# Causal attention on one core: the scores of two heads in one call, and a new written-out order of the attention's calls on all engines

## The chip, the cores and the metric

One of the eight cores of a Trainium2 chip runs the whole program. The metric is the device time of one execution in microseconds (us), as the median of several runs.

## The reference

Two layers on x of 2 x 1024 x 512 in float32. The change touches the first attention alone; the rest is an NF4-quantized feed-forward part, a block-masked linear part and a mixture of low-rank experts. The attention, cut to what matters (H = 32 query heads, KV = 8 key/value heads, HD = 128, T = 1024):

```python
q, k, v = (layernorm(x) @ w for w in (wq, wk, wv))     # split into heads
q = q * cos + rotate_half(q) * sin                     # the same for k
k, v = repeat(k, 4), repeat(v, 4)                      # 4 query heads share one k and v
scores = q @ k.T / sqrt(HD)
scores = where(tril, scores, -inf)                     # causal mask
att = softmax(scores)
out = (att @ v) @ wo                                   # added to x
```

## The kernel before, in words

The program runs in phases with a barrier between them: a first norm, the attention, the feed-forward part, and the last two parts. The attention phase does a loop over the 8 key/value heads (`kv`), and in it over the 2 sequences (`b`): 16 batches. In the same time, other engines quantize pieces of the three feed-forward weights (`nf4_...`) for the next phase.

To keep float32 accuracy, every operand of a matmul is split into a rounded part `hi` and a rest `lo` (type float32r), and each product is three matmuls: hi*hi, hi*lo, lo*hi. ScalarE (ACT) makes the `hi` part with a copy, VectorE (DVE) or GpSimd (POOL) subtracts it to get `lo`.

In a batch, the 1024 tokens are 8 query tiles `t` of 128 rows, each with the 4 query heads of the group, and 4 quarters `m` of 256 tokens. TensorE (PE) works on these calls:

- `project(m, u)` (L656, matmuls L669 to L671): 24 matmuls of 256 columns from the quarter's x; u = 0 gives k and v, u = 1 and 2 the queries of two heads each. The result sits in one bank of PSUM until ACT's `leave(m, u)` (L968) has copied it out. Before that DVE multiplies it by the cosine (`turn_cos`); after it POOL multiplies the swapped copy by the sine and adds (`turn_sin` L516, line L521, then `turn_add`), ACT makes `hi` (`split_q`, `split_k`), and POOL makes `lo` (`split_q` L534, line L537).
- `score(t, r)` (L680): the scores of query tile t against all keys up to it, for head r. Heads r and r + 2 share PSUM banks, so a score waits until the exponent of head r of two heads before has read them. Up to 512 keys are one bank, more are two banks of half the keys each. The causal mask is added by PE itself: a bfloat16 matmul of the identity with a 128 x 128 mask (L698) between the first and the second of the three matmuls (L695, L700, L701) of the last bank.
- `turn_probs(t, j)` (L704, line L708): four 128 x 128 transposes of the exponentials, one for each head, into a ring of two banks. ACT and DVE split each into pT (`split_probs`).
- `weigh(t, j)` (L715, lines L85 to L87 of the helper `split3`): three matmuls of 512 columns, the values of key tile j weighed with pT, summed up in one bank over j. The first one of a tile (j = 0) waits until DVE's `scale_output` (L1245, line L1251) has emptied that bank of the tile before.
- `output(t)` (L726, also L85 to L87): 12 matmuls of 512 columns with wo.

DVE takes the row maximum of a score (`row_max`), ACT the exponent with the row sum (`exponent`), and DVE inverts the sums (`invert`, L1208). The inverses reach the layout of the output through memory: SyncE (SP) stores them (`store_inverse`, L391), and loads them back onto all partitions (`load_scale_row`, 256 KB, L398); `scale_output(t)` waits for that row. SP also loads x for the quarters (`load_x`, 1 MB, L369, which waits until the quarter of two before is projected), the next head's weights (`load_w_again`, only where b is 1, which waits for POOL's `split_w` of the piece before) and the nf4 pieces (`load_nf4_again`, `store_nf4`).

Each engine has its calls of a batch in an order written out by hand (one `batch` function for each: L458 SP, L594 POOL, L762 PE, L1033 ACT, L1311 DVE). An engine works its list strictly in this order, and a call whose semaphore isn't there yet holds up all calls behind it. Calls such as `bank_left`, `ring_left`, `y_left`, `v_left`, `scores_left` and ACT's `weighed` are waits alone. Tile 8 of a batch stands for tile 0 of the next, quarters 4 and 5 for its first two.

Of the kernel before, what the change touches and what calls it, by code (L numbers as in the profile page):

```python
# [237 lines left out]
def phase_attention(nc, x, ps, ident, ident_bf, causal, xT_dram, wq, wk, wv, wo, cosT, sinT, w1, w2, w3, dq1, dq2, dq3):  # L238

    with ExitStack() as ctx:  # L240
# [120 lines left out]
        with nc.Block() as block:  # L361
            @block.sync
            def _(sp):
# [94 lines left out]
                def batch(kv, b):  # L458
                    store_inverse(kv, b, 1)
                    load_scale_row(kv, b, 1)  # L460
                    store_inverse(kv, b, 2)
                    load_x(kv, b, 3)
                    load_scale_row(kv, b, 2)
                    if b == B - 1:
                        load_w_again(kv, 0)
                    store_inverse(kv, b, 3)
                    load_scale_row(kv, b, 3)
                    store_inverse(kv, b, 4)
                    load_scale_row(kv, b, 4)
                    if b == B - 1:  # L470
                        load_w_again(kv, 1)
                    store_inverse(kv, b, 5)
                    load_scale_row(kv, b, 5)
                    load_x(kv, b, 4)
# [3 lines left out]
                    load_x(kv, b, 5)  # L478
                    if b == B - 1:
                        load_w_again(kv, 3)  # L480
                    load_x(kv, b, 6)
                    load_scale_row(kv, b, 6)
                    store_inverse(kv, b, 7)
                    store_nf4(B * kv + b, 0)
                    load_nf4_again(kv, b)
                    load_scale_row(kv, b, 7)
                    store_nf4(B * kv + b, 1)
                    store_inverse(kv, b, 8)
                    load_scale_row(kv, b, 8)
# [16 lines left out]
            def _(pool):  # L506
# [87 lines left out]
                def batch(kv, b):  # L594
# [8 lines left out]
                    split_output(kv, b, 0)  # L603
                    turn_sin(kv, b, 2, 0)
                    turn_add(kv, b, 2, 0)
                    turn_sin(kv, b, 2, 1)
                    turn_add(kv, b, 2, 1)
                    split_output(kv, b, 1)
                    split_q(kv, b, 2, 1)
                    split_k(kv, b, 2)  # L610
                    turn_sin(kv, b, 2, 2)
                    turn_add(kv, b, 2, 2)
# [6 lines left out]
                    if b == B - 1:  # L619
                        split_w(kv + 1, 0)  # L620
# [3 lines left out]
                    turn_sin(kv, b, 3, 2)  # L624
                    turn_add(kv, b, 3, 2)
                    split_q(kv, b, 3, 2)
                    nf4_values(kv, b, 1)
                    split_output(kv, b, 4)
                    nf4_rescale(kv, b, 0)
                    if b == B - 1:  # L630
                        split_w(kv + 1, 1)
                    split_output(kv, b, 5)
                    if b == B - 1:
                        split_w(kv + 1, 2)
                    turn_sin(kv, b, 4, 0)
                    turn_add(kv, b, 4, 0)
                    turn_sin(kv, b, 4, 1)
                    turn_add(kv, b, 4, 1)
                    split_k(kv, b, 4)
                    split_q(kv, b, 4, 1)  # L640
                    turn_sin(kv, b, 4, 2)
                    turn_add(kv, b, 4, 2)
                    split_q(kv, b, 4, 2)
                    split_output(kv, b, 6)
# [10 lines left out]
            def _(pe):  # L655
# [24 lines left out]
                def score(kv, b, t, r):  # L680

                    s, m = t % TB, t // 2
                    n = tile_no(kv, b, t)
                    if r % 2 == 0:
                        pe.wait_ge(q_ready, 2 * quarter_no(kv, b, m) + r // 2 + 1)
                    if r == 0:
                        pe.wait_ge(k_ready, quarter_no(kv, b, m) + 1)
                    if not (isinstance(n, int) and n == 0 and r < 2):
                        pe.wait_ge(exp_done, REP * n + r - 1)
                    banks, cols = score_cut(s)  # L690
                    q = (slice(None), m % 2, r, q_cols(s))
                    for k in range(banks):
                        out = ps[:, 2 * (r % 2) + k, 0:cols]
                        keys = slice(k * cols, (k + 1) * cols)
                        pe.matmul(out, qT_hi[q], kT_hi[:, keys], start=True, stop=False)  # L695
                        if k == banks - 1:
                            last = P * (s + 1) - k * cols
                            pe.matmul(ps[:, 2 * (r % 2) + k, last - P:last], ident_bf[:, :], causal[:, :],  # L698
                                      start=False, stop=False)
                        pe.matmul(out, qT_hi[q], kT_lo[:, keys], start=False, stop=False)  # L700
                        mm = pe.matmul(out, qT_lo[q], kT_hi[:, keys], start=False, stop=True)  # L701
                    mm.then_inc(s_full, 1)
# [53 lines left out]
                for r in range(REP):  # L756
                    if r == 2:
                        pe.wait_ge(v_ready, 1)
                    score(0, -1, 8, r)
                pe.wait_ge(wo_zeroed, 2)  # L760

                def batch(kv, b):  # L762
                    score(kv, b, 1, 0)
                    bank_left(kv, b, 1, 0)
                    project(kv, b, 1, 1)
                    v_left(kv, b, 0)
                    turn_v(kv, b, 1)
                    score(kv, b, 1, 1)
                    score(kv, b, 1, 2)
                    turn_probs(kv, b, 0, 0)  # L770
                    bank_left(kv, b, 1, 1)
                    project(kv, b, 1, 2)
                    score(kv, b, 1, 3)
                    weigh(kv, b, 0, 0)
                    y_left(kv, b, -2)
                    output(kv, b, -1)
                    turn_probs(kv, b, 1, 0)
                    score(kv, b, 2, 0)
                    turn_probs(kv, b, 1, 1)
                    score(kv, b, 2, 1)  # L780
                    bank_left(kv, b, 1, 2)
                    project(kv, b, 2, 0)
                    weigh(kv, b, 1, 0)
                    weigh(kv, b, 1, 1)
                    score(kv, b, 2, 2)
                    score(kv, b, 2, 3)
                    bank_left(kv, b, 2, 0)
                    project(kv, b, 2, 1)
                    turn_probs(kv, b, 2, 0)
                    turn_probs(kv, b, 2, 1)  # L790
                    score(kv, b, 3, 0)
                    score(kv, b, 3, 1)
                    y_left(kv, b, -1)
                    output(kv, b, 0)
                    weigh(kv, b, 2, 0)
                    bank_left(kv, b, 2, 1)
                    project(kv, b, 2, 2)
                    score(kv, b, 3, 2)
                    turn_probs(kv, b, 2, 2)
                    weigh(kv, b, 2, 1)  # L800
                    score(kv, b, 3, 3)
                    y_left(kv, b, 0)
                    output(kv, b, 1)
                    weigh(kv, b, 2, 2)
                    turn_probs(kv, b, 3, 0)
                    turn_probs(kv, b, 3, 1)
                    bank_left(kv, b, 2, 2)
                    turn_v(kv, b, 2)
                    y_left(kv, b, 1)
                    score(kv, b, 4, 0)  # L810
                    v_left(kv, b, 1)
                    score(kv, b, 4, 1)
                    weigh(kv, b, 3, 0)
                    turn_probs(kv, b, 3, 2)
                    ring_left(kv, b, 3, 3)
                    turn_probs(kv, b, 3, 3)
                    weigh(kv, b, 3, 1)
                    v_left(kv, b, 2)
                    output(kv, b, 2)
                    score(kv, b, 4, 2)  # L820
                    weigh(kv, b, 3, 2)
                    score(kv, b, 4, 3)
# [3 lines left out]
                    score(kv, b, 5, 0)  # L826
                    turn_probs(kv, b, 4, 0)
                    score(kv, b, 5, 1)
                    bank_left(kv, b, 3, 0)
                    output(kv, b, 3)  # L830
                    turn_probs(kv, b, 4, 1)
                    weigh(kv, b, 4, 0)
                    y_left(kv, b, 3)
                    project(kv, b, 3, 1)
                    turn_probs(kv, b, 4, 2)
                    ring_left(kv, b, 4, 3)
                    turn_probs(kv, b, 4, 3)
                    score(kv, b, 5, 2)
                    weigh(kv, b, 4, 1)
                    bank_left(kv, b, 3, 1)  # L840
                    project(kv, b, 3, 2)
                    score(kv, b, 5, 3)
                    weigh(kv, b, 4, 2)
                    turn_probs(kv, b, 4, 4)
                    weigh(kv, b, 4, 3)
                    bank_left(kv, b, 3, 2)
                    turn_v(kv, b, 3)
                    score(kv, b, 6, 0)
                    turn_probs(kv, b, 5, 0)
                    weigh(kv, b, 4, 4)  # L850
                    turn_probs(kv, b, 5, 1)
                    score(kv, b, 6, 1)
                    ring_left(kv, b, 5, 2)
                    turn_probs(kv, b, 5, 2)
                    weigh(kv, b, 5, 0)
                    weigh(kv, b, 5, 1)
                    turn_probs(kv, b, 5, 3)
                    score(kv, b, 6, 2)
                    weigh(kv, b, 5, 2)
                    turn_probs(kv, b, 5, 4)  # L860
                    score(kv, b, 6, 3)
# [3 lines left out]
                    v_left(kv, b, 3)  # L865
                    output(kv, b, 4)
                    score(kv, b, 7, 0)
                    ring_left(kv, b, 6, 0)
                    turn_probs(kv, b, 6, 0)
# [4 lines left out]
                    score(kv, b, 7, 1)  # L874
                    turn_probs(kv, b, 6, 1)
                    score(kv, b, 7, 2)
                    ring_left(kv, b, 6, 2)
                    turn_probs(kv, b, 6, 2)
                    bank_left(kv, b, 4, 0)
                    output(kv, b, 5)  # L880
                    weigh(kv, b, 6, 0)
                    ring_left(kv, b, 6, 3)
                    turn_probs(kv, b, 6, 3)
                    weigh(kv, b, 6, 1)
                    y_left(kv, b, 5)
                    project(kv, b, 4, 1)
                    score(kv, b, 7, 3)
                    ring_left(kv, b, 6, 4)
                    turn_probs(kv, b, 6, 4)
                    weigh(kv, b, 6, 2)  # L890
# [47 lines left out]
            def _(act):  # L938
# [94 lines left out]
                def batch(kv, b):  # L1033
# [89 lines left out]
                    if b == B - 1:  # L1123
                        split_w(kv + 1, 1)
# [1212 lines left out]
```

## Time and profile before

| What | us |
|---|---|
| median of 3 runs | 2974.06 |
| lowest and highest of them | 2968.01, 2978.12 |
| the profiled execution, its own time | 2971.67 |
| span of its instructions | 2969.9 |

The profile shows one execution. Its engines are PE (TensorE; PEld its weight loads), DVE (VectorE), ACT (ScalarE), POOL (GpSimd) and SP (SyncE, which issues the DMA transfers). A timeline row gives the start in us from the span's first instruction, the duration, engine, line, operation and operands; matmuls are pipelined, so a matmul's own cost is the distance from its start to the start of the next, not its duration. In brackets stands how long the engine was idle before the row, and what ended that. The scores' line L695 runs from 103.6 to 2249.6 us, so the 16 batches are some 134 us each; most timeline rows here are of the batch kv = 3, b = 1.

### The profile page before, as it was taken

How to read it: one execution, taken by the hardware profiler on the slowest of the kernel's cores; microseconds unless marked ns; L12 is line 12 of the kernel's file. 1: busy time of each engine (PE TensorE's matmuls, PEld its weight loads, DVE VectorE, ACT ScalarE, POOL GpSimd, SP SyncE). 2: the span in 40 equal slices, each digit the busy share in tenths (PEclk: the TensorE clock that was granted, in tenths of full speed). 3: DMA queues.
4: the chain of work that ended last, by engine and by line, in shares of the span. 5: the costliest groups of instructions: out<-in, count | busy, mean ns of one | idle time of the engine just before them, and what ended most of it. 6: DMA issues, size and time to landing. Idle time of an engine off the chain costs nothing. (4 is left out here: it accounts for less than half of the span.)

```text
span 2969.9 us, 51083 instructions
## 1 busy us (share of the span) xinstructions
PE 2793.9 (94%) x16552; PEld 2408.7 (81%) x16552; DVE 1972.2 (66%) x3203; ACT 1605.6 (54%) x3243; POOL 1085.7 (37%) x878
## 2 busy tenths in 40 slices
PE   3799999999999999999999999999996899998999
PEld 2688888888888888888788888888885788887898
DVE  4476777777777777777677777777775454547544
ACT  2466666666666666666666666666664211115311
POOL 0534444554444354544535454554542000002100
PEclk9899999999999999999999999999997999999999
DMA  6212312231322223122313312231315000002000
GB/s 233 64 41 80 91 38 74 51 92 44 92 51 78 70 58 89 29 77 72 85 27 94 91 35 73 54 89 47 92 41 141 11 31 22 21 11 57 15 18 25
DMA packets 119473, 185.84 MB, mean 63 GB/s; under 512 B 26352, under 2 KB 69488, under 8 KB 119088
## 3 DMA queue, kind: packets, MB, share of 16 engines
q1 hardware_dynamic: 119216, 182.56, 22.2%
q8 instruction: 143, 2.34, 0.3%
q14 instruction: 114, 0.93, 0.2%
HBM read 160.10 MB, written 22.42 MB: 61 GB/s over the span
## 5 line engine op out<-in xcount | busy, mean ns | idle before, releaser
L1008 ACT CAST a_pT_hi<-ps 128x512 fp32r<-128x512 f32 x576 | 335.5, 587 | 335.5 <-PE ps L708 215.1
L669 PE MATMUL ps<-a_xq,a_w_hi 128*128 128x256 f32 x1568 | 453.2, 289 | 38.0 <-DMA a_xq<-xT_scratch 14.8
L1205 DVE TENSOR_REDUCE a_nmax<-ps 128x1 f32<-128x128 f32 (+7 forms) x516 | 384.6, 751 | 133.3 <-PE ps L701 125.6
L1215 DVE TENSOR_TENSOR a_pT_lo<-ps,a_pT_hi 128x512 fp32r<-128x512 f32 x576 | 388.5, 683 | 102.3 <-ACT a_pT_hi L1008 100.0
L670 PE MATMUL ps<-a_xq,a_w_hi 128*128 128x256 f32 x1568 | 449.4, 287 | 0.0
L671 PE MATMUL ps<-a_xq,a_w_lo 128*128 128x256 f32 x1568 | 449.1, 286 | 0.0
L521 POOL TENSOR_TENSOR a_swapped<-a_swapped,a_sin 128x512 f32<-128x512 f32 (+1 forms) x196 | 231.7, 1182 | 456.6 <-ACT a_swapped L978 400.0
L669 PEld LDWEIGHTS ps<-a_xq,a_w_hi 128*128 128x128 f32 x1568 | 306.9, 196 | 49.2 <-ACT a_swapped L978 17.0
L670 PEld LDWEIGHTS ps<-a_xq,a_w_hi 128*128 128x128 f32 x1568 | 306.6, 196 | 4.9
L953 ACT ACTIVATE q_sign<-q_val 128x576 bf16<-128x576 f32 x416 | 282.1, 687 | 47.1 <-DVE q_neg L1294 40.6
L671 PEld LDWEIGHTS ps<-a_xq,a_w_lo 128*128 128x128 f32 x1568 | 306.4, 195 | 0.0
L700 PE MATMUL ps<-a_kT_lo,a_qT_hi 128*128 128x512 f32 (+5 forms) x772 | 301.8, 391 | 0.0
L85 PE MATMUL ps<-a_pT_hi,a_v_hi 128*128 128x512 f32 x576 | 255.6, 444 | 41.6 <-DVE a_o_raw L1251 41.6
L695 PE MATMUL ps<-a_kT_hi,a_qT_hi 128*128 128x512 f32 (+5 forms) x772 | 280.2, 363 | 15.1 <-issue 11.4
L548 POOL TENSOR_TENSOR a_oT_lo<-a_o_raw,a_oT_hi 128x512 fp32r<-128x512 f32 x129 | 167.2, 1296 | 345.7 <-ACT a_oT_hi L1015 345.7
L701 PE MATMUL ps<-a_kT_hi,a_qT_lo 128*128 128x512 f32 (+5 forms) x772 | 263.5, 341 | 0.0
L537 POOL TENSOR_TENSOR a_qT_lo<-a_turned,a_qT_hi 128x512 fp32r<-128x512 f32 x130 | 190.5, 1466 | 161.5 <-ACT a_qT_hi L988 160.4
L86 PE MATMUL ps<-a_pT_lo,a_v_hi 128*128 128x512 f32 x576 | 232.0, 403 | 0.0
L87 PE MATMUL ps<-a_pT_hi,a_v_lo 128*128 128x512 f32 x576 | 230.4, 400 | 0.0
L1003 ACT ACTIVATE a_probs_odd<-ps,a_nmax 128x256 f32<-128x256 f32 (+3 forms) x256 | 203.9, 796 | 33.6 <-DVE a_nmax L1205 32.4
L1003 ACT ACTIVATE a_probs_even<-ps,a_nmax 128x128 f32<-128x128 f32 (+3 forms) x260 | 179.1, 689 | 59.7 <-DVE a_nmax L1205 58.5
L85 PE MATMUL ps<-a_wo_hi,a_oT_hi 128*128 128x512 f32 x516 | 207.5, 402 | 3.4 <-POOL a_oT_lo L548 3.4
(203 smaller groups left out, 6668.8 us busy)
## 6 DMA issues: line engine op xcount, KB each, us to landing
a_xq<-xT_scratch SPq DMA_DIRECT2D x67, 1024.0 KB, 6.3
a_scale_row<-inv_scratch SPq DMA_DIRECT2D x129, 256.0 KB, 4.2
q_raw<-in_L_ffn_w_dram SPq DMA_DIRECT2D x51, 192.0 KB, 3.4
a_w_raw<-in_L_attn_wq_dram SPq DMA_DIRECT2D x18, 512.0 KB
dq_scratch<-q_deq SPq DMA_DIRECT2D x96, 96.0 KB, 2.8
xT_scratch<-n_xT SPq DMA_DIRECT2D x16, 512.0 KB, 2.6
a_wo_raw<-in_L_attn_wo_dram SPq DMA_DIRECT2D x9, 512.0 KB, 5.6
a_w_raw<-in_L_attn_wo_dram SPq DMA_DIRECT2D x9, 512.0 KB, 7.1
```

The costliest lines, as they stand in the source:

```text
L85: pe.matmul(out, l_hi, r_hi, start=start, stop=False)
L669: pe.matmul(out, w_hi[:, u, k, cols], x_hi, start=k == 0, stop=False)
L670: pe.matmul(out, w_hi[:, u, k, cols], x_lo, start=False, stop=False)
L671: mm = pe.matmul(out, w_lo[:, u, k, cols], x_hi, start=False, stop=k == KD - 1)
L695: pe.matmul(out, qT_hi[q], kT_hi[:, keys], start=True, stop=False)
L700: pe.matmul(out, qT_hi[q], kT_lo[:, keys], start=False, stop=False)
L701: mm = pe.matmul(out, qT_lo[q], kT_hi[:, keys], start=False, stop=True)
L953: nc.scalar.activation(nf_sign[:, (half + k) % 2, :], nf_val[:, :], ACT.Sign, bias=-offset, scale=scale) \
L1003: nc.scalar.activation(tile_probs(s, r), scores(s, r), ACT.Exp, bias=nmax[:, s % 2, r:r + 1], accum_out=rsum[:, s % 2, r:r + 1]).then_inc( ...
L1008: nc.scalar.copy(pT_hi[:, ring_slot(t, j), :], ps[:, ring_bank(t, j), :]).then_inc(ring_hi_done, 1)
L1205: nc.vector.tensor_reduce(nmax[:, s % 2, r:r + 1], scores(s, r), mybir.AxisListType.XY, ALU.max, negate=True).then_inc(max_done, 1)
L1215: nc.vector.tensor_tensor(pT_lo[:, m, :], ps[:, ring_bank(t, j), :], pT_hi[:, m, :].bitcast(F32), ALU.subtract).then_inc(ring_free, 1)
```

## The change

On PE, `score` becomes `score_pair`: heads r and r + 1 in one call. First the hi*hi matmuls of both, then both masks next to each other, then the other two products of each head. The number of matmuls is the same.

```diff
-                def score(kv, b, t, r):
+                def score_pair(kv, b, t, r):
...
+                    for head in (r, r + 1):
+                        if not (isinstance(n, int) and n == 0 and r == 0):
+                            pe.wait_ge(exp_done, REP * n + head - 1)
+                        for k in range(banks):
+                            q, out, keys = part(head, k)
+                            pe.matmul(out, qT_hi[q], kT_hi[:, keys], start=True, stop=False)
+                    for head in (r, r + 1):
+                        last = P * (s + 1) - (banks - 1) * cols
+                        pe.matmul(ps[:, 2 * (head % 2) + banks - 1, last - P:last], ident_bf[:, :], causal[:, :],
+                                  start=False, stop=False)
+                    for head in (r, r + 1):
+                        for k in range(banks):
+                            q, out, keys = part(head, k)
+                            pe.matmul(out, qT_hi[q], kT_lo[:, keys], start=False, stop=False)
+                            mm = pe.matmul(out, qT_lo[q], kT_hi[:, keys], start=False, stop=True)
+                        mm.then_inc(s_full, 1)
```

All five lists of calls are in a new order; apart from the scores and the calls that are waits alone, each holds the same calls as before. The lists where the text needs them, one call after the other (`*`: only where b is 1):

```
SP before: store_inverse 5, load_scale_row 5, load_x 4, load_w_again 2*, store_inverse 6, load_x 5,
           load_w_again 3*, load_x 6, load_scale_row 6, store_inverse 7, store_nf4 0, load_nf4_again,
           load_scale_row 7, store_nf4 1, store_inverse 8, load_scale_row 8
SP after:  store_inverse 5, load_w_again 1*, store_nf4 0, load_x 5, load_scale_row 5, load_w_again 2*,
           store_inverse 6, load_scale_row 6, load_nf4_again, store_inverse 7, load_scale_row 7,
           store_inverse 8, load_x 6, load_scale_row 8, load_w_again 3*, store_nf4 1

PE after, from project(3,2) to weigh(7,0) (waits alone left out, but for two):
           project(3,2), weigh(4,3), weigh(4,4), turn_probs(5,0), turn_probs(5,1), score_pair(6,0),
           weigh(5,0), turn_v(3), turn_probs(5,2), turn_probs(5,3), weigh(5,1), output(4), weigh(5,2),
           turn_probs(5,4), turn_probs(5,5), weigh(5,3), score_pair(6,2), weigh(5,4), weigh(5,5),
           project(4,0), turn_probs(6,0), score_pair(7,0), turn_probs(6,1), turn_probs(6,2), weigh(6,0),
           bank_left(4,0), output(5), ..., weigh(6,6), bank_left(4,1), project(4,2), weigh(7,0)
PE after, before tile 4: project(2,2), score_pair(3,2), weigh(2,0), turn_probs(2,2), output(1), weigh(2,1),
           weigh(2,2), turn_probs(3,0), turn_probs(3,1), score_pair(4,0)

POOL after: ..., turn_sin(2,2), split_q(2,1), turn_add(2,2), ...
            ..., turn_sin(3,2), split_output 4, turn_add(3,2), split_q(3,2), split_w 0*, split_output 5, ...
POOL before: ..., split_q(2,1), split_k 2, turn_sin(2,2), turn_add(2,2), ...
            ..., split_k 3, split_w 0*, turn_sin(3,1), ..., turn_sin(3,2), turn_add(3,2), split_q(3,2), ...

DVE after, around tile 5's scale: ..., row_max(6,3), scale_output 5, nf4_level, turn_cos(4,0), nf4_level,
            split_probs(6,0), row_max(7,0), ...
DVE after, end of the batch: ..., add_output 6, row_max(8,2), row_max(8,3), scale_output 7, invert 8
```

## Rows read from the trace of the kernel before

**Rows 1.** The page, parts 1 and 2: TensorE's busy time and granted clock.
```profile
PE 2793.9 (94%) x16552; PEld 2408.7 (81%) x16552; DVE 1972.2 (66%) x3203; ACT 1605.6 (54%) x3243; POOL 1085.7 (37%) x878
...
PEclk9899999999999999999999999999997999999999
```

**Rows 2.** Waits of TensorE: us in total, times, longest us.
```profile
PE ps L85 <- DVE a_o_raw L1251: 41.6, 16, 4.7
...
PE ps L669 <- ACT a_swapped L978: 12.6, 17, 4.5
...
PE ps L695 <- issue: 11.4, 7, 2.0
```

**Rows 3.** Waits of VectorE, same columns.
```profile
DVE a_o_raw L1251 <- DMA a_scale_row<-inv_scratch: 40.3, 16, 4.6
```

**Rows 4.** Timeline of SyncE in one batch (start us, us, what was issued).
```profile
1151.89 0.34 SPq L391 DMA_DIRECT2D inv_scratch<-a_rinv  x1
...
1157.64 0.37 SPq L369 DMA_DIRECT2D a_xq<-xT_scratch  x1
1158.20 0.34 SPq L398 DMA_DIRECT2D a_scale_row<-inv_scratch  x1
```

**Rows 5.** Timeline of VectorE, the same stretch.
```profile
1158.25 0.75 DVE L1294 SCALAR_TENSOR_TENSOR q_pos<-q_sign,q_pos 128x576 f32<-128x576 bf16 x1
1159.47 0.69 DVE L1215 TENSOR_TENSOR a_pT_lo<-ps,a_pT_hi 128x512 fp32r<-128x512 f32 x1 [0.47 <-ACT a_pT_hi L1008]
...
1163.64 1.07 DVE L1251 TENSOR_TENSOR a_o_raw<-ps,a_scale_row 128x512 f32<-128x512 f32 x1 [2.26 <-DMA a_scale_row<-inv_scratch]
```

**Rows 6.** Timeline of TensorE, the same stretch.
```profile
1164.77 0.60 PE L85 MATMUL ps<-a_pT_hi,a_v_hi 128*128 128x512 f32 x1 [2.35 <-DVE a_o_raw L1251]
```

**Rows 7.** Windows behind these waits: length, PE busy, clock, DMA share, GB/s.
```profile
228.20:232.20 4.00, 3.95 (x18) 0.70 0.78 202
...
2238.40:2242.40 4.00, 4.00 (x12) 0.50 0.62 179
```

**Rows 8.** Timeline of TensorE, one head's score of tile 1 with its mask.
```profile
1051.66 0.28 PE L695 MATMUL ps<-a_kT_hi,a_qT_hi 128*128 128x256 f32 x1
1051.79 0.23 PE L698 MATMUL ps<-causal,ident_bf 128*128 128x128 bf16 x1
1051.82 0.36 PE L700 MATMUL ps<-a_kT_lo,a_qT_hi 128*128 128x256 f32 x1
1052.02 0.28 PE L701 MATMUL ps<-a_kT_hi,a_qT_lo 128*128 128x256 f32 x1
1052.14 0.60 PE L708 MATMUL ps<-ident,a_probs_even 128*128 128x128 f32 x4
```

**Rows 9.** Line L398, the scale row's load: landing.
```profile
DMA to landing us min/median/max: 3.0/4.2/7.7
```

**Rows 10.** Timeline of TensorE after project(3, 2) of that batch.
```profile
1115.64 0.34 PE L695 MATMUL ps<-a_kT_hi,a_qT_hi 128*128 128x384 f32 x1
...
1117.05 0.40 PE L86 MATMUL ps<-a_pT_lo,a_v_hi 128*128 128x512 f32 x1
1117.29 0.39 PE L87 MATMUL ps<-a_pT_hi,a_v_lo 128*128 128x512 f32 x1
```

**Rows 11.** Timeline of GpSimd from that project on.
```profile
1117.82 1.29 POOL L521 TENSOR_TENSOR a_swapped<-a_swapped,a_sin 128x512 f32<-128x512 f32 x1 [0.44 <-ACT a_swapped L978]
...
1123.16 1.29 POOL L537 TENSOR_TENSOR a_qT_lo<-a_turned,a_qT_hi 128x512 fp32r<-128x512 f32 x1 [2.62 <-ACT a_qT_hi L988]
...
1125.72 1.30 POOL L548 TENSOR_TENSOR a_oT_lo<-a_o_raw,a_oT_hi 128x512 fp32r<-128x512 f32 x1 [0.15 <-ACT a_oT_hi L1015]
...
1129.69 2.41 POOL L509 TENSOR_TENSOR a_w_lo<-a_w_raw,a_w_hi 128x1024 fp32r<-128x1024 f32 x1
```

**Rows 12.** Windows across loads; the last column is GB/s.
```profile
1153.00:1158.00 5.00, 5.00 (x39) 4.73 (x38) 4.87 (x6) 3.58 (x7) 4.36 (x4) 1.00 0.92 182
1158.00:1164.00 6.00, 4.42 (x30) 3.60 (x28) 2.82 (x6) 3.50 (x6) 2.30 (x3) 1.00 0.99 374
```

More of the change, by code:

```diff
@@ L477, in batch @@
                     store_inverse(kv, b, 6)
-                    load_x(kv, b, 5)
+                    load_scale_row(kv, b, 6)
+                    load_nf4_again(kv, b)
+                    store_inverse(kv, b, 7)
+                    load_scale_row(kv, b, 7)
+                    store_inverse(kv, b, 8)
+                    load_x(kv, b, 6)
+                    load_scale_row(kv, b, 8)
                     if b == B - 1:
                         load_w_again(kv, 3)
[L481 to L486, printed above, removed]
                     store_nf4(B * kv + b, 1)
-                    store_inverse(kv, b, 8)
-                    load_scale_row(kv, b, 8)
                 with sp.Fori(0, KV) as kv:
@@ L690, in score @@
                     banks, cols = score_cut(s)
[L691 to L701, printed above, removed]
@@ L755, in _ @@
                 project(0, -1, 5, 0)
[L756 to L759, printed above, removed]
+                score_pair(0, -1, 8, 0)
+                pe.wait_ge(v_ready, 1)
+                score_pair(0, -1, 8, 2)
                 pe.wait_ge(wo_zeroed, 2)
                 def batch(kv, b):
-                    score(kv, b, 1, 0)
                     bank_left(kv, b, 1, 0)
                     project(kv, b, 1, 1)
+                    turn_probs(kv, b, 0, 0)
+                    score_pair(kv, b, 1, 0)
+                    weigh(kv, b, 0, 0)
+                    bank_left(kv, b, 1, 1)
+                    project(kv, b, 1, 2)
+                    score_pair(kv, b, 1, 2)
+                    y_left(kv, b, -2)
+                    output(kv, b, -1)
+                    score_pair(kv, b, 2, 0)
+                    turn_probs(kv, b, 1, 0)
+                    turn_probs(kv, b, 1, 1)
                     v_left(kv, b, 0)
                     turn_v(kv, b, 1)
[L768 to L780, printed above, removed]
                     bank_left(kv, b, 1, 2)
@@ L864, in batch @@
                     weigh(kv, b, 5, 3)
[L865 to L869, printed above, removed]
+                    score_pair(kv, b, 6, 2)
                     weigh(kv, b, 5, 4)
@@ L1140, in batch @@
-                    exponent(kv, b, 7, 1)
-                    if b == B - 1:
-                        split_w(kv + 1, 2)
                     nf4_sign(kv, b, 1, 6)
@@ L1157, in batch @@
-                    split_q(kv, b, 4, 1)
-                    nf4_sign(kv, b, 1, 10)
+                    exponent(kv, b, 7, 0)
+                    exponent(kv, b, 7, 1)
+                    split_probs(kv, b, 6, 3)
+                    split_probs(kv, b, 6, 4)
+                    nf4_sign(kv, b, 1, 8)
+                    if b == B - 1:
+                        split_w(kv + 1, 2)
+                    split_probs(kv, b, 6, 5)
+                    exponent(kv, b, 7, 2)
                     weighed(kv, b, 6, 4)
@@ L1160, in batch @@
                     split_probs(kv, b, 6, 6)
-                    weighed(kv, b, 6, 5)
+                    exponent(kv, b, 7, 3)
+                    split_k(kv, b, 4)
+                    leave(kv, b, 4, 1)
+                    nf4_sign(kv, b, 1, 9)
                     split_probs(kv, b, 7, 0)
-                    leave(kv, b, 4, 2)
-                    split_probs(kv, b, 7, 1)
-                    nf4_sign(kv, b, 1, 11)
-                    split_output(kv, b, 6)
-                    weighed(kv, b, 7, 0)
@@ L1168, in batch @@
-                    split_probs(kv, b, 7, 2)
+                    split_output(kv, b, 6)
+                    weighed(kv, b, 6, 6)
+                    split_probs(kv, b, 7, 1)
+                    nf4_sign(kv, b, 1, 10)
+                    split_q(kv, b, 4, 1)
+                    split_probs(kv, b, 7, 2)
+                    nf4_sign(kv, b, 1, 11)
+                    split_probs(kv, b, 7, 3)
+                    leave(kv, b, 4, 2)
+                    nf4_sign(kv, b, 1, 12)
+                    split_v(kv, b, 4)
```

445 lines of the change are left out of this document (210 added, 235 removed).

## The prediction

> **What bounds the kernel now.** I read the page first: TensorE (PE) is busy for 94% of the span, at full clock in nearly all slices [rows 1]. So the attention, some 2150 us of the 2972, is a PE-bound stage, and only two things can move it: PE time that a call needs, and time in which PE waits. The view of who waited for whom says where PE waits [rows 2]. One entry is large: the first matmul of a weigh (L85) waits for DVE's a_o_raw, 41.6 us in 16 waits, one in each batch. The others are 12.6 us before a projection (mostly 0.7 at each batch's start) and 11.4 at the jump back of the loop over kv ("issue", seven times). The same view of DVE names who is really late: a_o_raw waits 40.3 us, 16 times, for the DMA of the scale row [rows 3].
>
> The timeline of one batch shows why. The inverse of tile 6 is stored at 1151.89, but its row is issued only at 1158.20, right behind a load of x at 1157.64 [rows 4]. That is load_x(6), which stands ahead of load_scale_row(6) on SP's list and waits until PE has projected quarter 4. DVE then gets its row at 1163.64 after 2.26 us of idling [rows 5], and PE starts weigh(7, 0) at 1164.77 after 2.35 us [rows 6]. The wait has a second price: ten of the 16 windows behind it show a granted clock below 1.00, first 0.70, last 0.50 [rows 7]; 1.00 is the level of 2.4 GHz, 0.50 that of 1.2, and it falls where PE has idled. The reader is to see a stall made by the order of one queue, not by missing speed.
>
> **The change part by part.** The sum is made against the profiled execution, 2971.7 us, which is 2.4 under the median of the runs.
>
> *Masks.* In a score with its mask, L695 to the transposes take 0.48 us (1051.66 to 1052.14); three matmuls of 256 columns at the 0.12 of the last one are 0.36, so a mask costs 0.12 [rows 8]. Its own start is followed by the next after 0.03 to 0.04, but the matmul behind it takes 0.20 in place of 0.12: most of the price lies in the matmul that follows a mask, and of two masks side by side only the second is followed by one. What the other then costs no row shows. Ends: 0.04 (the recorded step behind a mask) and 0.12 (as now). I take 0.06, half the step of 256 columns, as a mask has 128; this is nearer to the lower end, as the step behind the mask is. That saves 0.06 for each of 258 pairs (16 batches x 16, and 2 ahead): 15.5 us, bounds 0 and 21. The Trainium skill ("TensorE: Matmul & The Clock Gate", section Back-to-back issue gap) speaks for less: it gives some 81 ns for each matmul of 128 columns in a stream where every one loads its weights, by which a pair would save 0.04 and the sum would be 5 us higher. No row here shows two such matmuls in a row.
>
> *The scale row of tile 6.* SP's new list has load_scale_row(6) right behind store_inverse(6), and load_x(6) behind store_inverse(8). By the rows, a row lands 4.2 us after its issue, 7.7 at most [rows 9]; issued 1.5 us behind the store at 1151.89 it would have been there by 1161, ahead of the 1161.4 at which DVE began to idle [rows 4, 5]. In the new order DVE's invert(6) follows its split of turn_probs(6, 2), behind which PE still has an output, a project, a pair, seven weighs and six turn_probs until weigh(6, 6) ends: 16 us (prices below), of which the splits and two levels ahead of invert(6) take some 5 and store and row 1.5 + 4.2. So the wait goes: 41.6 us [rows 2]. With it goes the lowered clock: a window of 4 us at mean clock c has lost 4 x (1 - c); over the ten windows that is 16.7 us [rows 7]. Together 58.
>
> *The scale row of tile 5, where b is 1.* Here the new list makes a wait that there wasn't. load_scale_row(5) now stands behind load_w_again(1), store_nf4(0) and load_x(5), and load_w_again(1) waits for POOL's split_w(0), which has moved behind split_q(3, 2). Counted from the end of project(3, 2) (1115.64 in the batch of the rows [rows 10]): turn_sin starts 2.2 later and takes 1.3; split_output(4) waits for the scale of tile 4 and ACT's copy, about 4.3, to 5.6; turn_add 1.3, to 6.9; ACT's copy 0.6 and two handovers, to 7.8; split_q 1.3, split_w 2.4 [rows 11]: 11.5, with handovers 12. SP then issues a weight load, three stores and x at some 0.5 each, and the row at 15. Ahead of it are 0.5 + 0.3 + 1.0 MB, so I take 6 us to landing, nearer the slowest row (7.7) than the fastest (3.0) [rows 9]: 21. DVE has scale_output(5) 1.07, a level 0.75, a turn_cos and a level of at most that, and a split 0.69 before weigh(6, 0) can run: 4.0 [rows 5]. PE gets there after 8 weighs (three steps of 0.235 [rows 10], 5.6), output(4) (12 of these, 2.8), project(4, 0) (24 of 0.12, 2.9), 9 turn_probs (0.44 each: four steps of 0.11, by the 0.60 of [rows 8] less the last one's tail, 4.0), turn_v 0.2, and the pairs (6, 0), (6, 2) and (7, 0) (2.6, 2.6, 2.9): 23.6. So PE waits 21 + 4.0 - 23.6 = 1.4, in 8 batches 11 us, and with half a us of lowered clock each 15. Bounds: nothing (row in 3.0), and 32 (row in 7.7, a full us of clock).
>
> *Handovers of the pairs.* A pair's first head waits for the exponent of the head two before, as now; both heads then hold PE, and behind it nothing can slip in. Most pairs have over a us of lead by such sums, but four steps are tight: pair (4, 0) behind POOL's split_q(2, 1), (6, 0) behind split_q(3, 1), (8, 0) behind split_q(4, 1), project(4, 2) behind ACT's leave(4, 1). I take 0.5 us in each batch, 8 us; bounds 0 and 2 us a batch (32), the latter as long as the wait that goes.
>
> *The rest.* The 0.7 us at a batch's start stay: weigh(0, 0) and leave(1, 1) now wait on the same DVE and ACT calls (bound: all of it gone, 10 us less). The jump of the loop stays. load_x(6) comes late, behind invert(8) at the batch's end, but project(2, 0) needs it only 14 us into the next batch, and x lands well within that. After the last batch the transfers behind it (2 MB, 5.5 us at 374 GB/s [rows 12]) end the phase some 2 us later than the output does: +2, bounds 0 and 6. ACT's and DVE's lists hold the same work; it is hidden under PE as now, and costs one for one where DVE comes late, as in the term above.
>
> Sum: 2971.7 - 15.5 - 58 + 15 + 8 + 2 = 2923.
>
> **The rivals.**
> A. *No new wait.* If the row of tile 5 lands in 4 us and the tight steps hold, 2971.7 - 15.5 - 58 = 2898. For it: before, PE had no wait but those of [rows 2]. Against: the count of 12 us on POOL.
> B. *Two masks cost twice one mask.* The pair then saves nothing: 2938. For it: every mask of the trace has the same 0.12; against: the 0.20 sits in the matmul behind it [rows 8].
> C. *The row of tile 5 is served last and slowly.* At the 182 GB/s of one window, not the 374 of the next [rows 12], 2.1 MB need 11.4 us, the row lands at 12 + 1.5 + 11.4 = 25, and PE waits 5.3: 8 x 5.3 + 8 of clock = 50 in place of 15, 2958. The Trainium skill ("DMA: Bandwidth & Descriptors", section Queues, rings and completion order) has descriptors consumed in ring order on each DMA engine, which speaks for this one. The row issued half a us behind a load of x, which took 5.4 to land, fits that but doesn't decide it.
> D. *Slower: POOL holds up pair (4, 0) in every batch.* split_q(2, 1) now stands behind turn_sin(2, 2), so the pair waits for project(2, 2), cosine, ACT's leave, sine and split: 0.7 + 1.2 + 1.3 + 1.3 and handovers, 5, against 7.8 of PE work between (pair 1.6, three weighs, three turn_probs, an output). The lead is some 3 us; DVE has two levels and a split ahead of the cosine. To be slower than before the wait must eat 48 + 9 = 57 us, 3.6 in each batch, so the chain must come over 6.5 us late. At 6 us of waiting a batch: 2923 - 8 + 96 = 3011. Against: such a delay is longer than the whole of DVE's three calls.
> E. *The change doesn't do what it says.* Row 6 stays late for another reason, such as a late invert(6), and the 58 us stay: 2981. Against it speak the 16 us above.
>
> **How the numbers follow.** Chances: the forecast 0.45 (2908 to 2945), A 0.13, B 0.11, C 0.15, D 0.13, E 0.03. The range is 2896 to 2964: it takes in A, B and C and leaves out D, E and the worse part of C, where term and clock add up. About 0.3% (9 us) is what a measurement can tell, so faster is below 2965: forecast, A, B and 0.11 of C, 0.80; within 0.3%, the rest of C and E, 0.07; slower D, 0.13.
>
> **What would show it.** In the profile after: PE's wait for a_o_raw falls from 41.6 us, and what is left stands at weigh(6, 0) in b = 1 batches, with DVE waiting for the scale row; load_scale_row(6) issued within 2 us of store_inverse(6). A pair shows two L698 in a row, the distance from the first to the second some 0.06 (0.12 would be B), and only one long L700. Clock windows below 1.00 become rarer. The forecast is wrong where PE waits at new places for over 2 us a batch (the waits of L695 on POOL or ACT: D), or where the attention gets shorter but the next phase starts late on the last transfers.

## The result and the profile after

The changed kernel takes 2960.72 us, the median of 20 runs (2953.13 to 2969.56); the kernel before took 2972.02 beside it (20 runs). The ratio is 0.9957 (95% interval 0.9947 to 0.9967): 0.4% faster, 11 us, where 49 were forecast. The profiled execution after took 2969.56 us, 8.8 over its kernel's median, so the two profiled executions differ by 2.1 us alone. Its mean granted clock, 0.976, is the lowest of the kernel's 20 executions (up to 0.982; 0.980 in the profiled one before), so what is read from it on lowered clock is likely more than the median execution pays.

The page after stands against [rows 1]:

```profile
span 2967.8 us, 51091 instructions
PE 2784.4 (94%) x16552; PEld 2433.5 (82%) x16552; DVE 2003.9 (68%) x3203; ACT 1601.2 (54%) x3243; POOL 1093.8 (37%) x878
PEclk9899999999999999999999999999997999999999
```

PE does the same work in 9.5 us less (2793.9 before), and the span shrank by 2.1: PE waits longer than it did. The view of PE's waits, against [rows 2]:

```profile
PE ps L714 <- DVE a_pT_lo L1198: 25.3, 8, 3.6
PE ps L669 <- issue: 19.8, 7, 3.1
...
PE ps L701 <- issue: 8.8, 4, 3.1
...
PE ps L1624 <- DMA f_g_raw<-dq_scratch: 7.5, 1, 7.5
PE ps L85 <- DVE a_pT_lo L1198: 7.5, 12, 0.7
PE ps L669 <- ACT a_swapped L964: 5.7, 2, 4.1
```

The 41.6 us for a_o_raw are gone. In their place stand 25.3 at the transposes (L714), once in each batch with b = 1, and "issue" at the jump of the loop has grown from 11.4 to 19.8 + 8.8 us: a first idle time in all seven jumps, now before a project, and in four of them a second, between the two masks of a pair some 7 us later.

**The masks** went as forecast. A pair of tile 1 in the timeline of PE, against [rows 8]:

```profile
1051.32 0.29 PE L701 MATMUL ps<-causal,ident_bf 128*128 128x128 bf16 x2
1051.41 0.36 PE L706 MATMUL ps<-a_kT_lo,a_qT_hi 128*128 128x256 f32 x1
1051.62 0.28 PE L707 MATMUL ps<-a_kT_hi,a_qT_lo 128*128 128x256 f32 x1
1051.73 0.28 PE L706 MATMUL ps<-a_kT_lo,a_qT_hi 128*128 128x256 f32 x1
```

Two masks take 0.09, and the matmul behind them 0.21 in place of 0.12: 0.18 a pair, where two masks apart cost 0.24. That is the 0.06 taken (only the pairs of a batch's first tile, of 128 keys, save less, 0.01).

**The scale row of tile 5**, in the batch kv = 3, b = 1; first SP, then POOL, DVE and PE, against [rows 4], [rows 11], [rows 5] and [rows 6]:

```profile
1124.58 0.32 SPq L391 DMA_DIRECT2D inv_scratch<-a_rinv  x1
1130.00 0.42 SPq L380 DMA_DIRECT2D a_w_raw<-in_L_attn_wq_dram  x1
1130.60 1.34 SPq L413 DMA_DIRECT2D dq_scratch<-q_deq  x3
1132.09 0.40 SPq L369 DMA_DIRECT2D a_xq<-xT_scratch  x1
1132.68 0.40 SPq L398 DMA_DIRECT2D a_scale_row<-inv_scratch  x1
```

```profile
1126.93 2.90 POOL L509 TENSOR_TENSOR a_w_lo<-a_w_raw,a_w_hi 128x1024 fp32r<-128x1024 f32 x1
```

```profile
1139.30 1.06 DVE L1234 TENSOR_TENSOR a_o_raw<-ps,a_scale_row 128x512 f32<-128x512 f32 x1 [5.01 <-DMA a_scale_row<-inv_scratch]
...
1142.89 0.68 DVE L1198 TENSOR_TENSOR a_pT_lo<-ps,a_pT_hi 128x512 fp32r<-128x512 f32 x1
```

```profile
1143.62 1.11 PE L714 MATMUL ps<-ident,a_probs_even 128*128 128x128 f32 x4 [2.64 <-DVE a_pT_lo L1198]
```

The inverse is stored at 1124.58, and SP then stands until POOL's split_w(0) ends at 1129.83; the row leaves at 1132.68, and DVE has it at 1139.30. PE waits at turn_probs(6, 2), whose bank of the ring DVE must empty first.

**The jump.** The end of one kv and the start of the next, PE after and PE before:

```profile
1180.20 0.40 PE L87 MATMUL ps<-a_pT_hi,a_v_lo 128*128 128x512 f32 x1
1183.23 0.38 PE L669 MATMUL ps<-a_xq,a_w_hi 128*128 128x256 f32 x1 [2.63 <-issue]
```

```profile
1180.67 0.40 PE L87 MATMUL ps<-a_pT_hi,a_v_lo 128*128 128x512 f32 x1
1182.38 0.38 PE L695 MATMUL ps<-a_kT_hi,a_qT_hi 128*128 128x256 f32 x1 [1.32 <-issue]
```

The views don't list an engine's branches, but the trace records them. For this jump, and for one with a second idle time (us; a fetch is a DMA of 16 KB on the instruction queue q8):

```
               branch: start, length   last matmul   next matmul   fetches: start, length
before, kv 4   1178.64  3.34           1180.67       1182.38       1179.66 1.06    1182.71 2.33
after,  kv 4   1179.72  3.33           1180.20       1183.23       1180.72 0.94    1183.96 2.84
after,  kv 5   1447.85  3.39           1448.33       1451.42       1448.84 1.00    1455.93 0.98
```

The branch takes 3.3 us in both kernels. What differs is how much work PE still has queued when it starts: its last matmul starts 2.03 us later before, 0.48 after. The branch starts when PE's sequencer has passed the last wait of its list, that of weigh(7, 7) for DVE's split of the last block. That split ends later. DVE after, then DVE before:

```profile
1178.88 0.69 DVE L1198 TENSOR_TENSOR a_pT_lo<-ps,a_pT_hi 128x512 fp32r<-128x512 f32 x1 [1.24 <-ACT a_pT_hi L994]
```

```profile
1177.04 1.45 DVE L1215 TENSOR_TENSOR a_pT_lo<-ps,a_pT_hi 128x512 fp32r<-128x512 f32 x2
```

It ends at 1179.57 after and at 1178.49 before, and each branch starts 0.15 us behind it. ACT's new list has leave(5, 0) ahead of its own split of that block, the old one behind it; so DVE idles 1.24 us for it. The second idle time belongs to the second fetch: in the jump to kv = 5, load_x(6) is issued at 1450.57 and lands at 1458.48, the fetch starts only at 1455.93, and PE stands from 1455.3 to 1458.41. In all four of them PE goes on 1.4 to 1.5 us behind the end of the second fetch, as each branch here ends 1.3 to 1.4 us behind the end of the first; the x itself lands anywhere from 2.0 us before PE goes on to 1.3 us after, so PE doesn't stand for it. Both idle times are followed by a lowered clock; windows of after across that jump (length, PE, PEld, DVE, ACT and POOL busy, clock, DMA share, GB/s):

```profile
1451.00:1454.60 3.60, 3.18 (x26) 3.18 (x27) 1.14 (x3) 0.00 (x0) 1.66 (x2) 1.00 0.63 114
1454.60:1457.10 2.50, 0.70 (x7) 0.52 (x5) 1.38 (x2) 2.01 (x4) 0.68 (x2) 1.00 1.02 338
1457.20:1460.60 3.40, 2.19 (x8) 2.00 (x9) 1.22 (x3) 1.76 (x6) 2.23 (x2) 0.51 0.74 263
1460.70:1464.00 3.30, 3.30 (x17) 3.26 (x16) 1.77 (x2) 1.54 (x4) 2.13 (x2) 0.50 0.00 0
```

Over the attention, the stretches at 0.50 cost (length x 0.5, all summed) 22.2 us before, all of it behind the row of tile 6 and none at a jump; after it is 32.4, of which 17.1 lie at the jumps and 15.4 behind the row of tile 5.

### The profile page after: what moved, and what is told of

Read it like the earlier page. It is cut to its first block and busy times, and to the rows that moved or that the text cites. A ratio compares the mean times of both kernels' runs of the same rounds, so it can differ in the third digit from the quotient of the medians.

```text
span 2967.8 us, 51091 instructions
## 1 busy us (share of the span) xinstructions
PE 2784.4 (94%) x16552; PEld 2433.5 (82%) x16552; DVE 2003.9 (68%) x3203; ACT 1601.2 (54%) x3243; POOL 1093.8 (37%) x878
## 5 line engine op out<-in xcount | busy, mean ns | idle before, releaser
L669 PE MATMUL ps<-a_xq,a_w_hi 128*128 128x256 f32 x1568 | 456.2, 291 | 52.2 <-issue 19.8
L1188 DVE TENSOR_REDUCE a_nmax<-ps 128x1 f32<-128x128 f32 (+7 forms) x516 | 372.9, 746 | 24.9 <-PE ps L707 23.8
L521 POOL TENSOR_TENSOR a_swapped<-a_swapped,a_sin 128x512 f32<-128x512 f32 (+1 forms) x196 | 225.6, 1151 | 330.8 <-ACT a_swapped L964 238.7
L548 POOL TENSOR_TENSOR a_oT_lo<-a_o_raw,a_oT_hi 128x512 fp32r<-128x512 f32 x129 | 177.1, 1373 | 416.0 <-ACT a_oT_hi L1001 416.0
L706 PE MATMUL ps<-a_kT_lo,a_qT_hi 128*128 128x512 f32 (+5 forms) x772 | 279.0, 367 | 0.0
L1277 DVE SCALAR_TENSOR_TENSOR q_pos<-q_sign,q_pos 128x576 f32<-128x576 bf16 x224 | 256.6, 1146 | 3.1
L85 PE MATMUL ps<-a_pT_hi,a_v_hi 128*128 128x512 f32 x576 | 247.8, 430 | 7.5 <-DVE a_pT_lo L1198 7.5
L537 POOL TENSOR_TENSOR a_qT_lo<-a_turned,a_qT_hi 128x512 fp32r<-128x512 f32 x130 | 180.8, 1390 | 101.8 <-ACT a_qT_hi L974 101.7
L86 PE MATMUL ps<-a_wo_lo,a_oT_hi 128*128 128x512 f32 x516 | 207.6, 402 | 0.0
```

The lines of the kernel that those rows point to most:

```text
L85: pe.matmul(out, l_hi, r_hi, start=start, stop=False)
L86: pe.matmul(out, l_hi, r_lo, start=False, stop=False)
L669: pe.matmul(out, w_hi[:, u, k, cols], x_hi, start=k == 0, stop=False)
L1188: nc.vector.tensor_reduce(nmax[:, s % 2, r:r + 1], scores(s, r), mybir.AxisListType.XY, ALU.max, negate=True).then_inc(max_done, 1)
```

## The experiments

Times are medians; the kernel before ran beside each group (2975.58, 2974.17 and 2972.69 us), and the ratio to it is given. Us less or more are against the changed kernel's 2960.72, or, for edits of the kernel before, against its median beside them. The kernel before itself differs by 3.6 us between the groups, and by the intervals such a difference is known to some 4 to 8 us.

**One part of the change at a time.** SP's load of the row of tile 5, moved up in the changed kernel:

```diff
 store_inverse(kv, b, 5)
+load_scale_row(kv, b, 5)
 if b == B - 1:
     load_w_again(kv, 1)
 store_nf4(B * kv + b, 0)
 load_x(kv, b, 5)
-load_scale_row(kv, b, 5)
```

> The changed kernel, but SP loads the scale row of tile 5 right behind storing its inverse, ahead of the weight load that waits for POOL's split_w(0). My theory: the new wait of PE at the transposes of tile 6 (25.3 us in 8 batches) is made by this place in SP's list alone, so it goes, and with it some 13 us of lowered clock behind it; DVE's wait for the row (44.2 us) goes too; the time falls by 35 to 40 us against the changed kernel, to about 2923. Rival: DVE is late at that place by its own list (a scale, two levels, a turn and a split in a row), and the row only shows first: then PE keeps over 12 of the 25.3 us and the time falls by under 20 us.

2925.67 us, 35.0 less (ratio 0.9825, 0.9805 to 0.9846). The wait at L714 is gone from the view, the jump as it was (20.3 and 7.8). The place in SP's list made that wait, and DVE's own list did not.

POOL's split instead, back to an earlier place, SP's list untouched:

```diff
 nf4_values(kv, b, 1)
+if b == B - 1:
+    split_w(kv + 1, 0)
 turn_sin(kv, b, 3, 1)
...
 split_q(kv, b, 3, 2)
-if b == B - 1:
-    split_w(kv + 1, 0)
```

> The changed kernel, SP's list as changed, but POOL makes split_w(0) some 17 us earlier, behind nf4_values(1), where POOL idles 2.6 us. My theory: the row of tile 5 is late because the weight load ahead of it waits for this split, and not because three stores and a load of x are issued ahead of it; so with the split early the row lands at about 87 us of the batch, in time, and PE's wait at the transposes of tile 6 (25.3 us) falls under 4 us: 30 to 38 us less than the changed kernel, as with the row moved. Rival: the stores, x and weights ahead of the row hold it up by themselves: over 10 us of the wait stay and less than 22 us are gained.

2927.1 us, 33.6 less (0.9843, 0.9818 to 0.9868), and no wait at L714. DVE still waits a little for the row (44.2 us before this edit):

```profile
DVE a_o_raw L1234 <- DMA a_scale_row<-inv_scratch: 9.4, 8, 1.9
```

So the late split of the weights is the cause, as the prediction had it; the stores and the load of x alone keep the row within what PE has to do meanwhile.

ACT's split of the last block:

```diff
 exponent(kv, b, 8, 1)
+split_probs(kv, b, 7, 7)
 leave(kv, b, 5, 0)
-split_probs(kv, b, 7, 7)
```

> The changed kernel, but ACT makes its split of the last block of probabilities, split_probs(7, 7), ahead of leave(5, 0). My theory: PE's jump back of the loop is one branch of 3.3 us in both kernels, which starts once PE's sequencer has passed the last wait of the list, that for DVE's split of this block; the change made that wait end 1.05 us later, and the 0.5 us of matmuls then left no longer cover the branch. With the split earlier the idle time at the jump falls from 2.6 to 3.2 us to about 1.7 to 2.1, seven times: 7 to 8 us less than the changed kernel. Rival: the jump got longer because the fetch of instructions runs beside load_x(6) and the weights: then the first idle time stays at 2.8 us or more and the time stays within 3 us of the changed kernel.

2938.98 us, 21.7 less (0.9875, 0.9851 to 0.9899), three times what was expected. The first idle time did as expected:

```profile
PE ps L714 <- DVE a_pT_lo L1198: 24.1, 8, 4.1
...
PE ps L669 <- issue: 13.1, 7, 2.1
```

The 6.7 us by which it shrank are the smaller part. The second idle time, which was to stay, is gone too, and of the 17.1 us of lowered clock at the jumps 1.7 are left. With the jump over earlier, the second fetch starts 0.5 to 1.1 us behind PE's restart in all seven jumps (0.6 to 4.9 in the changed kernel), ahead of the bulk of load_x(6).

The transfers at the batch's end:

```diff
 load_scale_row(kv, b, 7)
+load_x(kv, b, 6)
+if b == B - 1:
+    load_w_again(kv, 3)
 store_inverse(kv, b, 8)
-load_x(kv, b, 6)
 load_scale_row(kv, b, 8)
-if b == B - 1:
-    load_w_again(kv, 3)
```

> The changed kernel, but load_x(6) and the last weight load stand behind the scale row of tile 7, some 10 us before the batch's end, and not behind the inverse of tile 8. My theory: the second idle time of PE some 7 us behind the jump (8.8 us in four of seven, longest 3.1) is a fetch of instructions that stands behind these transfers of 1.5 MB; it goes, with some 2 us of lowered clock; the first idle time stays at 2.8 to 3.2 us; the wait of the next phase for its first weights (7.5 us) falls towards the 4.3 of before. In all 10 to 14 us less than the changed kernel. Rival: the second idle time belongs to the new order of instructions behind the jump (a fetch that comes late whatever else is under way): then it stays, and the time stays within 3 us of the changed kernel.

2951.46 us, 9.3 less (0.9916, 0.9893 to 0.994), which can't be told from the expected 10 to 14:

```profile
PE ps L669 <- issue: 20.1, 7, 3.2
...
PE ps L1624 <- DMA f_g_raw<-dq_scratch: 4.2, 1, 4.2
```

The second idle time is gone with the transfers moved away (the second fetch starts 0.5 to 0.9 us behind the restart), the first is untouched. So they are two things: the branch, and a fetch behind a load of x; either edit removes the second.

The masks apart, in the otherwise unchanged new kernel:

```diff
-for head in (r, r + 1):
-    last = ...
-    pe.matmul(..., causal[:, :], ...)
 for head in (r, r + 1):
+    last = ...
+    pe.matmul(..., causal[:, :], ...)
     for k in range(banks):
```

> The changed kernel, but in a pair each head's mask again stands right ahead of its own products with the low keys, so that no two masks are side by side. My theory: the second of two masks costs 0.067 us (the step from the first to the second), a mask by itself 0.12: 0.05 to 0.065 us for each of 258 pairs, so 13 to 17 us more than the changed kernel. Rival, two masks cost twice one: no difference, within 3 us. Rival, the second mask takes 81 ns: about 10 us more.

2977.01 us, 16.3 more (ratio to before 1.0004, 0.9988 to 1.0019): 0.063 us for each of 258 pairs, with an uncertainty of some 5 us in the 16.3. The profiled execution also has a second idle time in all seven jumps (14.4 us in place of 8.8), so part of it may lie there. Without its masks the whole change is worth nothing that these runs can tell.

**The same things in the kernel before.** The row of tile 6 alone:

```diff
 store_inverse(kv, b, 6)
+load_scale_row(kv, b, 6)
 load_x(kv, b, 5)
...
 load_x(kv, b, 6)
-load_scale_row(kv, b, 6)
```

> The kernel before, with nothing changed but SP's load of the scale row of tile 6, which now stands right behind storing its inverse, ahead of three loads of x and weights. My theory: PE's 41.6 us in 16 waits and the 22 us that the lowered clock behind them took go: 58 to 64 us less than before, to about 2910 to 2916, so that this move alone would have beaten the whole change. Rival: DVE, freed there, is late at a later call of the same tile, and half of the wait comes back: 30 us less.

2913.9 us, 60.3 less (0.9802, 0.9784 to 0.9821): one line of one queue is worth five times the whole change, and the jump stays as it was before, at 9.7 us.

SP's whole new list in the kernel before, and nothing else; of the two SP lists of the change, what matters here:

```diff
 store_inverse(kv, b, 6)
-load_x(kv, b, 5)
-if b == B - 1:
-    load_w_again(kv, 3)
-load_x(kv, b, 6)
 load_scale_row(kv, b, 6)
...
 store_inverse(kv, b, 8)
+load_x(kv, b, 6)
 load_scale_row(kv, b, 8)
+if b == B - 1:
+    load_w_again(kv, 3)
+store_nf4(B * kv + b, 1)
```

> The kernel before with SP's whole list of the changed kernel, PE's, ACT's, DVE's and POOL's lists as before. My theory: the wait for the row of tile 6 goes (58 to 64 us), the row of tile 5 isn't late, since POOL's split of the weights stands early in this list, and the second idle time behind PE's jump appears, 1.5 to 3.5 us in most of the seven jumps, since load_x(6) is issued ahead of the fetch of instructions; the first idle time stays at 1.5 to 2.2. 40 to 55 us less than before. Rival: the second idle time is a matter of PE's new list and doesn't show here: 58 us less or more.

2932.7 us, 41.5 less (0.9855, 0.9834 to 0.9877). Against the run with the row alone it loses 18.8, and the waits show where:

```profile
PE ps L695 <- issue: 10.4, 7, 1.9
...
PE ps L695 <- ACT a_probs_odd L1003: 8.1, 7, 1.9
PE ps L698 <- issue: 5.8, 6, 1.3
```

The branch is as short as before (10.4). Behind it stand new idle times, 5.8 us on PE's own instructions and up to 8.1 on ACT's exponents, with the second fetch 1.6 to 2.9 us behind the restart (0.3 to 0.9 before); 11.9 us of clock are lost there. So the second idle time needs only SP's new list, not PE's new order. That in this list it is the new place of load_x(6) fits the run on the transfers above, which moved load_x(6) and the last weights together, but it was not tried alone. That ACT stood for its own instructions is likely, but was not tried either.

ACT's two calls exchanged in the kernel before:

```diff
-split_probs(kv, b, 7, 7)
 leave(kv, b, 5, 0)
+split_probs(kv, b, 7, 7)
```

> The kernel before with two calls of ACT exchanged: leave(5, 0) ahead of split_probs(7, 7), as in the changed kernel. My theory: DVE's split of that block ends 1.2 us later, PE's branch starts as much later, and the idle time at the jump grows from 1.5 to 2.2 us to 2.7 to 3.4, in seven jumps 8 to 9 us, with up to 15 us more where the clock is lowered behind it; no matmul waits for the split itself. 8 to 24 us more than before. Rival: the jump's length is set by the transfers beside it: no difference, within 3 us.

2983.03 us, 8.9 more (1.004, 1.0027 to 1.0054). The branch has 0.85 us of matmuls to hide behind in place of 2.02:

```profile
PE ps L695 <- issue: 19.3, 7, 3.3
```

**Together.** The changed kernel with the three moves shown above for the row of tile 5 (SP), the split of the last block (ACT) and load_x(6) with the last weights (SP):

> The changed kernel with the three moves of the first four runs together: the row of tile 5 right behind its inverse, ACT's split of the last block ahead of leave(5, 0), load_x(6) and the last weight load behind the row of tile 7. My theory: the three causes are separate places, apart from the second idle time behind the jump, which the second and the third each took away. So 35 (the row) + 22 (the split) + 3 to 5 (the next phase's first wait, the part of the third that the second doesn't hold) under the changed kernel: 2899 to 2903, under both kernels. Rival: the places share a cause (PE, relieved at one, waits at the next), and the sum is under 50: over 2911.

2904.09 us, 56.6 less than the changed kernel, 3 short of the expected, and under all kernels so far (0.9764, 0.9748 to 0.9781). The places are separate ones, but for the second idle time, which two of the moves share.

Then ACT's and DVE's last splits further up:

```diff
 # ACT
 split_probs(kv, b, 7, 6)
+split_probs(kv, b, 7, 7)
 exponent(kv, b, 8, 0)
 exponent(kv, b, 8, 1)
-split_probs(kv, b, 7, 7)
 # DVE
-turn_cos(kv, b, 5, 0)
 row_max(kv, b, 8, 1)
 split_probs(kv, b, 7, 6)
-split_v(kv, b, 4)
 split_probs(kv, b, 7, 7)
+turn_cos(kv, b, 5, 0)
+split_v(kv, b, 4)
```

> The kernel with the three moves, and ACT and DVE now make the splits of blocks 6 and 7 of tile 7 ahead of the two exponents, the cosine and the values that stood between them. My theory: the idle time at the jump is the branch's 3.4 to 3.8 us less the matmuls behind the last wait; DVE's last split ends 0.8 us earlier, so the idle time falls from 2.0 to 2.5 us (less 0.4 in the view of waits: 12.5 us in seven) to 1.2 to 1.7 (7 to 8 us in the view of waits): 4 to 6 us less than with the three moves, about 2899. Rival: PE's sequencer can't run further ahead of its matmuls, or DVE's list makes up what it gains: no difference, within 3 us.

2893.89 us, 10.2 less than with the three moves, the fastest kernel here (0.974, 0.9716 to 0.9764). The work behind the branch grew as expected, from 1.57 to 2.40 us, but the idle time fell less:

```profile
PE ps L669 <- issue: 10.1, 7, 1.6
```

10.1 from 12.5, where 7 to 8 were expected, since the branch itself took 3.7 to 4.2 us (3.3 to 3.9 with the three moves). The first fetch starts later in it, 1.3 to 1.9 us behind the branch's start, in place of 1.0 to 1.2 with the three moves; what holds it up is open. So is where the other part of the 10 us comes from, if it is there: by the ratios the gain is 7 us, known to some 8 us either way.

What a branch costs, over the seven jumps of each kernel, from the trace's records:

| kernel | branch (mean) | last matmul's start behind the branch's | "issue" there |
|---|---|---|---|
| before | 3.64 | 2.02 | 11.4 |
| before, ACT's calls exchanged | 3.60 | 0.85 | 19.3 |
| after | 3.49 | 0.48 | 19.8 |
| after, ACT's split earlier | 3.62 | 1.57 | 13.1 |
| three moves and the tail | 4.05 | 2.40 | 10.1 |

## Why the prediction missed

The forecast had the sign, and the range held the time (2896 to 2964), but the gain is a quarter of the 49 us. By its own steps (us; the traces' column is the difference of the two profiled executions):

| step | forecast | traces | runs |
|---|---|---|---|
| masks | -15.5 | 258 x 0.06 = -15.5 | 16.3 when taken back |
| row of tile 6 | -58 | -41.6 - 22.2 = -64 | -60.3 alone |
| row of tile 5 | +15 | 25.3 + 15.4 = +41 | -35.0 and -33.6 when cured |
| handovers of the pairs | +8 | 6.7 - 3.7 = +3 | |
| start of a batch | 0 | 5.7 + 7.5 - 12.6 = +1 | |
| jump of the loop | 0 | 28.6 - 11.4 + 17.1 = +34 | -21.7 when cured |
| end of the attention | +2 | 7.5 - 4.3 = +3 | |

The handovers are PE's waits for ACT's exponents at a pair's first matmuls (4.5 and 2.2 after; 3.0 and 0.7 before). The traces' column adds up to +2, and the two executions differ by -2; the other 4 us stay open.

Two terms make up the miss of 38 us: the jump, put at nothing, which cost 22 us by the run that cured it, and the row of tile 5, put at 15, which cost 34 to 35 by its two runs. That the time still fell into the range is in part luck: its upper end stood for B and C, which did not come, and nothing in it stood for the jump.

*The jump is the step that failed.* "The jump of the loop stays" was costed at nothing, and what hid it was not named. Its cover was there to be found: the branch hides behind the matmuls that PE has queued past its last wait, and the diff moves the call that ends this wait. The Trainium skill ("Runtime: NRT & Kernel Launch", section Instruction fetch mechanics) says that a taken branch whose target isn't in the window of fetched pages forces a fetch before execution can go on. The trace agrees: a fetch of 16 KB begins some 1.0 us into each branch recorded in the table of the jump above. The second idle time belongs to the same step. That x lands in time for project(2, 0) was right; that its transfer would stand ahead of the instructions PE needs 7 us later was not thought of.

*The row of tile 5* had its cause right, in each link: issue 15 us behind project(3, 2) (15.0: from 1117.65, where the next matmul starts, to 1132.68), landing at 21 (21.6), DVE's calls 4.0 (4.3). PE arrives 23.3 us behind it, not 23.6, as it needs DVE already at turn_probs(6, 2) and not at weigh(6, 0), the next call. Each is off by 0.3 to 0.6, and the wait is the small difference of these sums: 2.6 in this batch and 3.2 in the mean, in place of 1.4. With 1.9 us of clock for each where half a us was taken, the term is 35 to 41 in place of 15; the bound given, 32, was too low, as it allowed one us of clock.

*Rivals.* B falls: a pair saves 0.06. The Trainium skill ("TensorE: Matmul & The Clock Gate", section Back-to-back issue gap) puts a matmul of 128 columns at some 81 ns, by which an estimate would be 0.04 a pair, 10 us in all. The trace has a step of 0.067 between two masks, and the 16.3 measured is nearer to that, though with an uncertainty of some 5 us the runs alone don't firmly leave out the 10. C falls in its mechanism: the row lands 6.6 us behind its issue, not 11.4, though PE's wait is half way to its 5.3. D doesn't show: no wait of PE for POOL's splits of q is in the view. A and E fall with the waits above.

## What to carry to other kernels

- A loop's jump is a wait like any other: name what hides it. On the engine that bounds, here PE, that is the work queued behind the last semaphore wait of the body, so the call that satisfies this wait belongs early on its own engine, and bulk transfers don't belong beside the jump.
- Before a large reordering, try the one move that the wait points to. Here it gave 60 us alone; the rewrite, with that move and the masks in it, gave 11. Three of its other moves took 57 us back; some 9 us of the balance (60 + 16 - 57 = 20, where 11 were measured) are not traced to a cause.
- A predicted wait that is the difference of two sums of over 20 us can be off by its own size and more: here 1.4 us was forecast, and 2.6 in the one batch and 3.2 in the mean were measured. Such an error, times the number of batches and with the clock behind it, is the range to give.

## What was not expected of the hardware

- A jump back on PE is one branch of 3.3 to 4.2 us, and PE's matmuls run on meanwhile for as long as they were queued past it (0.48 to 2.40 us here).
- A large load can hold up a fetch of instructions. With the 1 MB of x issued 0.6 to 1.0 us before the branch ended (the changed kernel), the second fetch started 3.5 to 4.9 us behind PE's restart in five jumps of seven, and 0.6 to 0.7 in the other two. Issued at the branch's end or up to 0.5 us behind it (ACT's split earlier), or some 10 us ahead (the transfers moved), it left the fetch at 0.5 to 1.1 in all.
- One split that ends some 1.1 us later cost 8.9 us in one kernel and 21.7 in the other, where the second idle time hung on it too, though the view of waits has no idle time of PE for that split.
